# A second norm one slot sooner, and group 0's spectra, queries and correlations in another order

## The edit

Four things are done.

- `norm1` is 14 instead of 15 in group 0's table and 12 instead of 13 in the others, while `xturn` stays at 16 and 14.
- For group 0 TensorE makes the x spectra ahead of the keys' projection and the queries' projection ahead of the values'; ScalarE copies the x spectra out ahead of the keys.
- Group 0's correlations of sequences 2 and 3 go to `hid_ps[2]`, the bank that held its queries, and those of sequences 0 and 1 stay in `turn[1]`.
- A semaphore tells of each half of them, and VectorE starts its search for eight maxima on the first half. What is computed, and with how many products, stays the same.

```diff
--- before.py
+++ after.py
@@ -40,11 +40,11 @@
 
 
 FIRST = dict(ninth=0, ninth_off=1, weigh=2, lag_sum=3, turn=3, wspec=5, prod2=(6, 7), agg=9, scale=10, outproj=11,
-             residual=12, mean1=12, rstd1=13, norm1=15, xturn=16, split=17, route=17, decide=18, path=19, select=20,
+             residual=12, mean1=12, rstd1=13, norm1=14, xturn=16, split=17, route=17, decide=18, path=19, select=20,
              x=7, q=9, prod=(10, 11), corr=13, top=16, less8=17, scores=20, smax=21,
              ninth2=19, ninth2_off=22, weigh2=23)
 LATER = dict(lag_sum=0, turn=1, wspec=3, prod2=(4, 5), agg=7, scale=8, outproj=9,
-             residual=10, mean1=10, rstd1=11, norm1=13, xturn=14, split=15, route=16, decide=17, path=18, select=19,
+             residual=10, mean1=10, rstd1=11, norm1=12, xturn=14, split=15, route=16, decide=17, path=18, select=19,
              x=5, q=7, prod=(8, 9), corr=11, top=14, less8=15, scores=18, smax=20,
              ninth2=18, ninth2_off=21, weigh2=22)
 
@@ -287,6 +287,7 @@
         x_spec_ps, x_spec_done = sem("x_spec_ps"), sem("x_spec_done")
         k_ps, k_done, v_ps, v_done, q_ps = sem("k_ps"), sem("k_done"), sem("v_ps"), sem("v_done"), sem("q_ps")
         prod_done, corr_ps, top_done, less8_done = sem("prod_done"), sem("corr_ps"), sem("top_done"), sem("less8_done")
+        corr_half_ps = sem("corr_half_ps")
         neg_max_done, lag_exp_done, lag_w_done = sem("neg_max_done"), sem("lag_exp_done"), sem("lag_w_done")
         lag_wT_ps, lag_wT_done, w_spec_ps = sem("lag_wT_ps"), sem("lag_wT_done"), sem("w_spec_ps")
         prod2_done, agg_ps, agg_done = sem("prod2_done"), sem("agg_ps"), sem("agg_done")
@@ -317,6 +318,10 @@
 
         def q_bank(i):
             return (hid_ps[2], turn[1], turn[2], turn[2])[i]
+
+        def corr_of(i, b):
+
+            return by_seq(hid_ps[2] if i == 0 and b >= 2 else corr_bank(i))[:, b]
 
         def corr_bank(i):
             return turn[2] if i == 1 else turn[1]
@@ -544,6 +549,17 @@
                     pe.wait_ge(lag_exp_done, G)
                 project(x_spec, wq, bias_rows[0], dst).then_inc(q_ps, 1)
 
+            def correlate_first():
+
+                pe.wait_ge(table_in, 16)
+                for b in range(G):
+                    if b % 2 == 0:
+                        pe.wait_ge(prod_done, 3 * (b // 2 + 1))
+                    nc.tensor.matmul(corr_of(0, b), prod[:, b], cos, start=True, stop=False)
+                    last = nc.tensor.matmul(corr_of(0, b), prod_swap[:, b], neg_sin, start=False, stop=True)
+                    if b % 2 == 1:
+                        last.then_inc(corr_half_ps, 1)
+
             def inverse(dst, odd, halves=None):
 
                 for b in range(G):
@@ -555,9 +571,6 @@
 
             def correlate(i):
                 pe.wait_ge(table_in, 16)
-                if i == 0:
-                    inverse(corr_bank(0), neg_sin, prod_done).then_inc(corr_ps, 1)
-                    return
                 pe.wait_ge(prod_done, 3 * i + 6)
                 inverse(corr_bank(i), neg_sin).then_inc(corr_ps, 1)
 
@@ -770,12 +783,12 @@
 
             idle_products(11, mlp_ps[1])
             ctx_spectra(0, hid_ps[2])
+            x_spectra(0, turn[1])
             project_k(0, turn[2])
-            x_spectra(0, turn[1])
+            project_x(0, q_bank(0))
             project_v(0, turn[0])
-            project_x(0, q_bank(0))
             ctx_spectra(1, hid_ps[0])
-            correlate(0)
+            correlate_first()
             project_k(1, mlp_ps[0])
             project_v(1, mlp_ps[1])
             x_spectra(1, hid_ps[1])
@@ -833,7 +846,7 @@
 
                 act.wait_ge(less8_done, j + 1)
                 for b in range(G):
-                    nc.scalar.activation(lag_exp[:, b], by_seq(corr_bank(j))[:, b], ACT.Exp,
+                    nc.scalar.activation(lag_exp[:, b], corr_of(j, b), ACT.Exp,
                                          bias=neg_max[:, b:b + 1]).then_inc(lag_exp_done, 1)
 
             def guess_rstd(n, norm):
@@ -953,8 +966,8 @@
             copy(bias_sel[:], table[:, C_BIASSEL:C_BIASSEL + P]).then_inc(table_cast, 1)
             guess_rstd(0, 0)
             take_ctx_spectra(0, hid_ps[2])
+            take_x_spectra(0, turn[1])
             take_k(0, turn[2])
-            take_x_spectra(0, turn[1])
             take_v(0, turn[0])
             take_ctx_spectra(1, hid_ps[0])
             split_weights(w1_raw, w1_hi, w1_in, w1_hi_done, 0)
@@ -1073,15 +1086,18 @@
                     product(k_spec[:, j], q_bank(j), part, prod_done)
 
             def top_lags(j):
-                wait_alone(corr_ps, j + 1)
-                for b in range(G):
-                    last = nc.vector.max(top8[:, b], by_seq(corr_bank(j))[:, b])
+                if j > 0:
+                    wait_alone(corr_ps, j)
+                for b in range(G):
+                    if j == 0 and b % 2 == 0:
+                        wait_alone(corr_half_ps, b // 2 + 1)
+                    last = nc.vector.max(top8[:, b], corr_of(j, b))
                 last.then_inc(top_done, 1)
 
             def drop_eight(j):
                 wait_alone(top_done, j + 1)
                 for b in range(G):
-                    last = nc.vector.match_replace(corr_less8[:, b], top8[:, b], by_seq(corr_bank(j))[:, b], REMOVED)
+                    last = nc.vector.match_replace(corr_less8[:, b], top8[:, b], corr_of(j, b), REMOVED)
                 last.then_inc(less8_done, 1)
 
             def ninth_lag(j):
```

## What the kernel has to compute

```python
def xattn(q_in, kv):                         # q_in = layernorm(x), kv = ctx
    q, k, v = q_in @ Wq + bq, kv @ Wk + bk, kv @ Wv + bv
    corr = irfft(rfft(q) * conj(rfft(k)))    # over the 128 tokens, per channel
    weights, delay = top_k(corr, 9)          # nine best lags of each channel
    w = softmax(weights)
    agg = sum(w[i] * roll(v, -delay[i]))     # over the nine lags
    return agg @ Wo + bo

def fff(x, node_w, node_b, w1, b1, w2, b2):  # 16 leaves of 64 units, depth 4
    cur = 0
    for _ in range(4):
        cur = 2 * cur + 1 + (x @ node_w[cur] + node_b[cur] >= 0)
    sel = one_hot(cur - 15, 16)
    return sum over leaves of (relu(x @ w1 + b1) * sel) @ w2 + sel @ b2

x = x + xattn(layernorm(x), ctx)
n = layernorm(x)                             # the second norm
q, k, v = fff(n, *q_tree), fff(n, *k_tree), fff(n, *v_tree)
x = x + softmax(q @ k.T / sqrt(128)) @ v
```

## The kernel as it stood

| | |
|---|---|
| median of three runs | 228.93 us (228.53 to 228.96) |
| the profiled execution, and its span | 229.07 us, 227.3 us |
| TensorE products (PE) | 214.0 us busy, 94% of the span |
| VectorE (DVE) | 157.8 us, 69% |
| ScalarE (ACT) | 141.7 us, 62% |
| GpSimd (POOL) | 135.6 us, 60% |
| chain that ended last | PE 63%, DVE 13%, ACT 10%, DMA 4%, issue 4%, POOL 4% |

### One profiled run, no edit

The page is one execution under the profiler, slowest core; times in us unless marked ns, Lnnn a source line. Parts: engine busy times, 40 slices in busy tenths (PEclk is TensorE's granted clock), DMA queues, the critical chain, the costliest instruction groups (busy, mean ns, idle before and its releaser), DMA issues.

```text
span 227.3 us, 3534 instructions
## 1 busy us (share of the span) xinstructions
PE 214.0 (94%) x1109; PEld 174.3 (77%) x1113; DVE 157.8 (69%) x380; ACT 141.7 (62%) x291; POOL 135.6 (60%) x129
## 2 busy tenths in 40 slices
PE   7888888999999999999999999999989999999993
PEld 5876785887888667778887887868858878888882
DVE  2568876796668994786598978585797535655463
ACT  3436663664735576686454797385558675888851
POOL 4291808588544567965646476088566721989830
PEclk9999999999999999999999999999999999999999
DMA  6999000039200000774300000972100029640001
GB/s 199 312 332 320 3 0 3 17 81 198 78 18 1 0 0 20 152 159 104 96 0 0 0 4 20 227 166 73 43 0 0 0 52 216 158 104 1 1 3 46
DMA packets 19171, 18.24 MB, mean 80 GB/s; under 512 B 1360, under 2 KB 18032, under 8 KB 19152
## 3 DMA queue, kind: packets, MB, share of 16 engines
q1 hardware_dynamic: 18960, 17.83, 31.1%
q10 hardware_dynamic: 192, 0.18, 0.3%
HBM read 16.56 MB, written 1.44 MB: 79 GB/s over the span
## 4 chain that ended last, share of the span: by engine, by line
PE 63%; DVE 13%; ACT 10%; DMA 4%; issue 4%; POOL 4%; DVEq 0%; SPq 0%; another core or an unknown queue 0%; POOLq 0%
PE hid_ps L638 7%; PE hid_ps L640 7%; PE hid_ps L639 7%; PE mlp_ps L668 7%; PE mlp_ps L669 7%; PE mlp_ps L676 7%; POOL masked_lo L471 3%; PE turn_ps L552 3%; ACT masked_hi L862 3%; PE turn_ps L553 3%; DVE gated L1160 2%; DVE x_norm L1017 2%; DMA w_raw<-leaf_rows_dram 2%; PE turn_ps L581 2%; PE turn_ps L593 2%
## 5 line engine op out<-in xcount | busy, mean ns | idle before, releaser
L471 POOL TENSOR_TENSOR masked_lo<-gated,masked_hi 128x512 fp32r<-128x512 f32 x74 | 94.8, 1295 | 58.4 <-ACT gated L868 57.4
L1160 DVE SCALAR_TENSOR_TENSOR gated<-hid_ps,b_col,w_raw 128x512 f32<-128x512 f32 x76 | 56.1, 748 | 31.6 <-PE hid_ps L640 25.8
L862 ACT ACTIVATE masked_hi<-gated 128x512 fp32r<-128x512 f32 x76 | 47.8, 630 | 46.6 <-DVE gated L1160 46.2
L868 ACT ACTIVATE gated<-gated 128x512 f32<-128x512 f32 x74 | 45.8, 619 | 0.0
L668 PE MATMUL mlp_ps<-masked_hi,w_hi 128*128 128x512 f32 x96 | 41.0, 427 | 0.0
L638 PE MATMUL hid_ps<-x_hi,w_hi 128*128 128x512 f32 x96 | 38.9, 405 | 0.0
L639 PE MATMUL hid_ps<-x_lo,w_hi 128*128 128x512 f32 x96 | 37.9, 395 | 0.0
L640 PE MATMUL hid_ps<-x_hi,w_lo 128*128 128x512 f32 x96 | 37.9, 395 | 0.0
L676 PE MATMUL mlp_ps<-masked_lo,w_hi 128*128 128x512 f32 x96 | 37.9, 395 | 0.0
L669 PE MATMUL mlp_ps<-masked_hi,w_lo 128*128 128x512 f32 x96 | 37.9, 395 | 0.0
L446 POOL TENSOR_TENSOR w_lo<-w_raw,w_hi 128x1024 fp32r<-128x1024 f32 x6 | 14.2, 2384 | 14.0 <-DVE x_norm L1017 5.7
(11 more groups left out here) (146 smaller groups left out, 322.6 us busy)
## 6 DMA issues: line engine op xcount, KB each, us to landing
w_raw<-leaf_rows_dram SPq DMA_DIRECT2D x38, 256.0 KB, 4.5
w_raw<-w_dram SPq DMA_DIRECT2D x6, 512.0 KB, 7.5
ctx_sb<-ctx_dram SPq DMA_DIRECT2D x4, 256.0 KB, 5.8
out_dram<-x_all SPq DMA_DIRECT2D x3, 256.0 KB, 2.3
x_all<-x_dram SPq DMA_DIRECT2D x2, 256.0 KB, 4.3
x_all<-x_dram SPq DMA_DIRECT2D x1, 512.0 KB, 9.8
sel_raw<-sel_rows_dram SPq DMA_DIRECT2D x1, 432.0 KB, 8.6
leaf_rows_dram<-sel_raw SPq DMA_DIRECT2D x4, 96.0 KB, 1.7
```

Source lines behind the costliest of these rows:

```text
L471: nc.gpsimd.tensor_tensor(masked_lo[:, s % BUFFERS], gated[n % GATED_BUFFERS][:], masked_hi[:, s % BUFFERS].bitcast(F32), ALU.subtract).th ...
L862: nc.scalar.activation(masked_hi[:, s % BUFFERS], source, ACT.Relu).then_inc(masked_hi_done, 1)
L868: nc.scalar.activation(buf, buf, ACT.Relu).then_inc(gated_relu_done, 1)
L1160: nc.vector.scalar_tensor_tensor(gated[n % GATED_BUFFERS][:], hid_ps[s % HID_BANKS][:], b1_col[:, s:s + 1], masks[load % MASK_BUFFERS][:, ...
```

## Forecast, written ahead of the run

It took TensorE, 94% busy, as the body's limit and an engine-to-engine chain to group 0's first hidden units as the start's. 228.93 - 0.8 - 1.5 = 226.6 us, 226.8 with later mask products; range 225.9 to 228.0 us.

## Measured

New time over old: 0.9877, so faster.

The kernel after takes 226.43 us (median, 226.41 to 226.48), against 228.94 us before in the same runs: a ratio of 0.9877, 95% interval 0.9853 to 0.9902. That is 2.5 us less.

What follows compares the result with a forecast made beforehand.

Steps and rivals of the forecast that it cites:

- the likeliest case: Whole kernel: 226.6 us by the sum, 226.8 us with a little lost to later mask products; chance of faster 0.88.
- The body, minus 1.5 us: Body: the second norm starts sooner, so TensorE waits less for it, while the x_hi wait hardly moves; minus 1.5 us.
- The waits for the norm: Body: TensorE's waits of 2.1 us in all for the second norm, in its turn, shrink to about 0.6 us.
- the last one: Body, before the last group: only one mask product of 0.7 us is passed, so the norm starts 0.7 us sooner.
- The wait for x_hi: Body, behind the norm's turn: TensorE's 1.2 us wait for x_hi hardly moves, as TensorE comes sooner too.
- The start, minus 0.8 us: Start, up to group 0's first hidden units: spectral products begin about 0.8 us sooner and all behind moves along; minus 0.8 us.
- The first product of spectra: Start: queries ahead of values take a projection of some 1.1 us out of the chain; products start about 0.8 us sooner.
- the cost of the x spectra in first place: Start: TensorE stands until the last normalised input at 8.37 us, as keys no longer come before; 0.3 us back.
- The search by halves: Start: two banks and halves save VectorE another 0.6 us or so, but filler products end last, so TensorE's wait absorbs it.
- The other side: Body: late low part and hidden bank cost TensorE 1.2 us in each of three groups, start gains nothing: 231.0 us; slower 0.05.

## Afterwards

### Why the prediction was right, and where its steps were not

The time, 226.43 us, lies in the range of 225.9 to 228.0 us, and the gain of 2.5 us is near the 2.1 us forecast for the likeliest case. The main cause is the one forecast for the body: TensorE no longer stands still for the second norm. With the norm one slot sooner and nothing else changed, the stretch from the first hidden product to the last values' turn fell from 183.63 to 181.95 us, and TensorE's 2.1 us of waiting for the norm were gone from its list; the time fell by 1.1 us in the median (0.8 to 1.7). The changed start alone left that stretch at 183.54 us. In the kernel with both, 0.84 us come from the start and 1.76 us from the body, together the 2.6 us by which the span is shorter.

**The body, minus 1.5 us: it was 1.76 us.** The mechanism was right, its terms were not. The waits for the norm were to shrink from 2.1 to 0.6 us, read from the list of waits. By the time that the three turns of the norm take beyond the 0.60 us of one that runs through, TensorE lost 3.2 us before and 0.5 us after, so the gain was mis-sized: 2.8 us, not 1.5. In the first two places the norm, no shorter, began 3.5 and 3.7 us ahead of its turn (it had been 1.9 us) and the loss vanished. In the last one it began 2.4 us ahead (1.7 us), as forecast, and took 3.07 us instead of 3.62; there the 0.5 us are left. The wait for x_hi, the norm's rounded copy, was to hardly move: in the list it rose from 1.2 to 2.0 us, and it took back about 1.0 us, as the three places from turn to routing product are 1.8 us shorter and not 2.8. The earlier norm holds up mask products, which then come together, and ScalarE works off their activations before the copy. With that copy moved ahead of one relu the kernel took 225.18 us, 1.25 us less than with the change alone. The two errors had opposite signs, so that the sum came so near is in part luck.

**The start, minus 0.8 us: it was 0.84 us, but put together wrongly.** The first product of spectra was to come 0.8 us sooner through the queries' place ahead of the values; it came 0.51 us sooner. The step that failed is the cost of the x spectra in first place, taken as 0.3 us against a projection of 1.1 us; it was 0.6 us. TensorE can end them only with the last normalised input: at 9.00 us, where keys done first had put their end at 9.50 us. Both orders have two projections behind them (values and queries before, keys and queries after), so the gain is that half microsecond and no more.

**The search by halves, said to gain nothing because filler products end last: 0.3 us came there, but not through the search.** The filler products begin at 18.65 us before and 18.14 us after, and the turn of the lag weights 2.66 and 2.38 us behind that. In the kernel after it follows back to back: with eight fillers in place of ten it came 0.45 us sooner. In the kernel before it did not: it stood for the lag weights, which ended at 20.56 + 0.69 = 21.25 us. The end of a product in the profile had been read as the time at which TensorE is free, and that hid a wait of 0.28 us. With one bank and no halves, and the rest of the change in place, the start was 0.30 us longer and the kernel took 226.81 us. But there VectorE pauses for 0.4 us more ahead of the lag weights, as it does in the kernel before. With the same one bank and one more wait of VectorE the pause was gone and the start as short as with the halves; the search's own time then fits into the slack in front of TensorE. That kernel took 226.76 us all the same, so what the pause is worth in the whole time is open.

**The other side, 231.0 us through a norm that stands in front of one more mask product.** It did not come: TensorE's list of waits has none for a late hidden bank, since the mask products are four steps ahead of the products that use them. Two small losses stand behind the norm. From the routing products to the turn of the next values the kernel takes 13.08 us in the second place where it took 12.93 us, and 13.22 us in the last place where it took 12.93 us. In the last place all of it stands in the three routing products, which come 0.31 to 0.34 us apart and not 0.235, so it is not a cost of late masks. With the copy of x_hi moved ahead of a relu they come no closer, so why they do is open, and so is the 0.15 us of the second place.

### What to carry to other kernels

If the busiest engine waits for one producer, start the producer sooner, and then follow every other instruction that its engine now does later: what comes in a heap is passed on to the next engine's queue, and the wait moves there. To judge a reorder, count what is left between the input that comes last and the consumer; it gains only by how much the end of that input's own step moves. An engine is free before the modelled end of its last matmul: compare the distance from start to start with a place where two pieces run back to back.

### What the runs showed of the hardware

VectorE stood still for 0.52 us ahead of the lag weights in the kernel before, in that with the norm alone and in that with one bank and one wait, all its inputs being there; in the kernel after, in that with the start alone and in that with one bank but one more wait it was 0.1 us. The two kernels of one bank do the same work in the same order and differ in that wait alone, so the pause does not come from the work; it goes with the instructions around it, by one trace of each kernel. The Trainium skill, "Runtime: NRT & Kernel Launch", section "Instruction fetch mechanics", says that engines get their instructions in fixed blocks, ahead of use, at a cost that is mostly hidden at a block's edge. No run here shows a fetch, so whether this pause is one stays open.

The four pieces of the norm took 2.80 to 3.62 us in the body of the kernel before, where they took 1.12 us in the start. A piece of 128 x 128 took 0.33 us at least and up to 1.33 us, and GpSimd was at its subtractions then (1.295 us each in the mean). In the kernel after, the norm in front of the last group had two of them beside it in place of three, and took 3.07 in place of 3.62 us. Two pieces of the kernel before, each with the subtraction beside it:

```profile
166.04 1.30 POOL L471 TENSOR_TENSOR masked_lo<-gated,masked_hi 128x512 fp32r<-128x512 f32 x1 [2.01 <-ACT gated L868]
...
166.52 0.90 DVE L1017 TENSOR_SCALAR x_norm<-x_all,mean_var,rstd 128x128 f32<-128x128 f32 x1
...
167.30 1.28 POOL L471 TENSOR_TENSOR masked_lo<-gated,masked_hi 128x512 fp32r<-128x512 f32 x1
167.34 1.33 DVE L1017 TENSOR_SCALAR x_norm<-x_all,mean_var,rstd 128x128 f32<-128x128 f32 x1
```

The pieces end at 167.42 and 168.67 us, the subtractions at 167.34 and 168.58 us: whenever a piece begins beside a running subtraction, it ends 0.08 to 0.09 us behind it, in these two and in every other long piece of the two kernels. The Trainium skill, "SBUF — State Buffer", section "SBUF: two separate sides", says that VectorE and GpSimd share a pair of ports, which goes for a whole instruction to whichever starts first, a GpSimd one or a VectorE one in a 2-port mode or with two inputs in SBUF, while the other is blocked. By that rule such a piece lasts until the subtraction's end, and this trace agrees, with the 0.08 us between the two ends. Which mode the norm ran in no run here shows, and none took the subtractions away.
